# Folded score projection with a row offset, negated scores, and a compared tile and split end in the last graph

## The edit

Third layer: the weights of both projections are folded into one matrix in the setup, so that the scores are one projection of `h_t` times `h_t` itself; the part of the scores that depends on the row alone (a product of `h_t` with a column, and a constant) is worked out for each tile by eight products of one column and is given to ScalarE's relu as its bias. Such a term per row does not alter a softmax except through the relu. The tile of scores is written negated, with a minimum in place of the maximum, so that the accumulated minimum is the exponential's bias, and the exponential's scale is -1. The wait for the next graph's turned features moves from the second projection to the scores of tile 1. Last graph alone: in the fourth layer, the last of a head's eight tiles is made by one compare on VectorE, straight from PSUM, in place of a ramp on ScalarE and a minimum; the last mask products move into the head before the last, and their copy into the last head; VectorE closes the first half of the nodes and GpSimd the second, with a store for each half.

```diff
@@ -155,6 +155,7 @@
         ends = sb("ends", [P, T, 2 * HEADS])
         big_dst = sb("big_dst", [P, T, HEADS])
         neg_dst = sb("neg_dst", [P, T])
+        neg_last = sb("neg_last", [P, HEADS])
         beta = sb("beta", [P, T, HEADS])
         o1 = sb("o1", [P, HALF, C + 1])
...
@@ -179,8 +180,8 @@
         h0_parts = vp_sb[:, 0:3 * T * C].rearrange("p (k t c) -> p k t c", k=3, t=T)
         dense_max = h_t
         q_t = v_sb[:, 0:N]
-        k_t = v_sb[:, N:2 * N]
-        row_max = sb("row_max", [P, T])
+        qk_turned = v_sb[:, N:N + 2 * C].rearrange("p (i c) -> p i c", i=2)
+        offset = sb("offset", [P, T])
         neg_max = sb("neg_max", [P, T])
         row_sum = sb("row_sum", [P, T])
         o2 = sb("o2", [P, 2, C])
...
@@ -326,6 +328,10 @@
         COMPARED = 3
         RAMPS = T * (1 + HEADS) - COMPARED
+
+        def ramped(b):
+
+            return T if b + 1 < B else T - 1
         block = ctx.enter_context(nc.Block())
...
@@ -414,8 +420,12 @@
                 store_out(b)
             load_residual(B - 1, False)
             store_out(B - 2)
-            store_out(B - 1)
-            sp.wait_ge(stored, ZERO_ROWS + B * 16)
+
+            for half, ready, count in ((slice(0, HALF), last_half_ready, 2), (slice(HALF, T), x4_ready, B)):
+                sp.wait_ge(ready, count)
+                sp.sem_inc(requests_begun, 1)
+                sp.dma_start(out_d[B - 1][:, half, :], xres[:, half, :]).then_inc(stored, 16)
+            sp.wait_ge(stored, ZERO_ROWS + (B + 1) * 16)
         @block.gpsimd
...
@@ -445,9 +455,11 @@
                 pool.wait_ge(combined_ready, b + 1)
                 pool.sem_inc(gathers_begun, 1)
-                res = xres[:, :, :].rearrange("p t (h f) -> p t h f", h=HEADS)
-                n = all_out[:, :, :, 0:HD]
-                pool.tensor_tensor(n, n, recip[:, :, :].unsqueeze(3).broadcast_to([P, T, HEADS, HD]), ALU.mult)\
+                tiles = slice(0 if b + 1 < B else HALF, T)
+                count = tiles.stop - tiles.start
+                res = xres[:, tiles, :].rearrange("p t (h f) -> p t h f", h=HEADS)
+                n = all_out[:, tiles, :, 0:HD]
+                pool.tensor_tensor(n, n, recip[:, tiles, :].unsqueeze(3).broadcast_to([P, count, HEADS, HD]), ALU.mult)\
                     .then_inc(divided, 1)
                 pool.wait_ge(divided, b + 1)
                 pool.tensor_tensor(res, n, res, ALU.add).then_inc(x4_ready, 1)
...
@@ -682,22 +694,23 @@
                 turn(b, 1, 1)
                 if has_next:
                     next_turn_features(b + 1, NEXT_BANKS)
-                act.wait_ge(qk_done, b * 2 + 1)
-                act.activation(q_t, wide_e[0], ACT.Identity, bias=cols[:, 3:4], scale=SLOPE * SCORE_SCALE)\
-                    .then_inc(qk_ready, 1)
-                act.wait_ge(qk_done, b * 2 + 2)
-                act.activation(k_t, wide_e[1], ACT.Identity, bias=cols[:, 2:3]).then_inc(qk_ready, 1)
+                act.wait_ge(qk_done, b + 1)
+                act.activation(q_t, wide_e[0], ACT.Identity, bias=cols[:, 3:4]).then_inc(qk_ready, 1)
+                act.wait_ge(offsets_done, b + 1)
+                act.activation(offset[:, :], ps_m[:, 0:T], ACT.Identity, bias=cols[:, 5:6]).then_inc(act_own, own.one())
+                act.wait_ge(act_own, own.value)
                 for t in range(T + 1):
                     if t:
-                        act.wait_ge(neg_max_ready, b * T + t)
-                        act.activation(e_sb[(t - 1) % 2], e_sb[(t - 1) % 2], ACT.Exp, bias=neg_max[:, t - 1:t],
+                        act.wait_ge(masked_ready, b * T + t)
+                        act.activation(e_sb[(t - 1) % 2], e_sb[(t - 1) % 2], ACT.Exp, bias=neg_max[:, t - 1:t], scale=-1.0,
                                        accum_out=row_sum[:, t - 1:t]).then_inc(probs_ready, 1)
                     if t < T:
                         act.wait_ge(scores_done, b * T + t + 1)
                         if t >= 2:
                             act.wait_ge(masked_ready, b * T + t - 1)
-                        act.activation(e_relu[t % 2], wide_e[t % 2], ACT.Relu, scale=(1.0 - SLOPE) / SLOPE)\
+                        act.activation(e_relu[t % 2], wide_e[t % 2], ACT.Relu, bias=offset[:, t:t + 1],
+                                       scale=(1.0 - SLOPE) / SLOPE)\
                             .then_inc(relu_ready, 1)
                     if t == 0:
                         act.wait_ge(hp_done, b + 1)
...
@@ -731,7 +744,7 @@
                 split(b, 1, 0, 0)
                 ramps(b, 1, 0, range(2, 3))
                 split(b, 1, 0, 1)
-                ramps(b, 1, 0, range(3, T))
+                ramps(b, 1, 0, range(3, ramped(b)))
                 split(b, 1, 1, 0)
                 ramps(b, 1, 1, range(0, 3))
                 split(b, 1, 1, 1)
...
@@ -741,7 +754,7 @@
                         next_turn(b + 1, 1)
                         ramps(b, 1, head, range(3, T))
                     else:
-                        ramps(b, 1, head, range(0 if head > 1 else 3, T))
+                        ramps(b, 1, head, range(0 if head > 1 else 3, ramped(b)))
                     if has_next and head == AGG_COPY[0]:
                         next_turn(b + 1, 0)
                     if has_next and head - 2 in AGG_LINEAR:
...
@@ -1011,18 +1024,20 @@
                 keep_warm(3, ps_e[:, 0, :])
                 pe.wait_ge(h_t_ready, b * 6 + 4)
                 wide(wide_e[0], qk_w[:, 0, :], h_t).then_inc(qk_done, 1)
-                if has_next:
-
-                    pe.wait_ge(h0_t_ready, (b + 1) * 2 + 2)
-                wide(wide_e[1], qk_w[:, 1, :], h_t).then_inc(qk_done, 1)
-                pe.wait_ge(qk_ready, b * 2 + 2)
+                for t in range(T):
+                    last = pe.matmul(ps_m[:, t:t + 1], h_t[:, rows(t)], cols[:, 4:5], start=True, stop=True)
+                last.then_inc(offsets_done, 1)
+                pe.wait_ge(qk_ready, b + 1)
                 for t in range(T + 2):
                     if t < T:
+                        if has_next and t == 1:
+
+                            pe.wait_ge(h0_t_ready, (b + 1) * 2 + 2)
                         if t >= 2:
                             pe.wait_ge(masked_ready, b * T + t - 1)
                         for f in range(2):
                             o, c = wide_e[t % 2][:, f * 512:f * 512 + 512], slice(f * 512, f * 512 + 512)
-                            pe.matmul(o, q_t[:, rows(t)], k_t[:, c], start=True, stop=False)
+                            pe.matmul(o, q_t[:, rows(t)], h_t[:, c], start=True, stop=False)
                             last = pe.matmul(o, ident_big[:, :], far[:, parity, t, c], start=False, stop=True)
                         last.then_inc(scores_done, 1)
                     if t == 0:
...
@@ -1094,7 +1109,10 @@
                         if head and j == ALL_AFTER:
                             if head % 3 == 0:
                                 pe.wait_ge(all_ready, b * 3 + head // 3)
-                            values_of_all(head)
+                            if has_next or head < HEADS - 1:
+                                values_of_all(head)
+                            if not has_next and head == HEADS - 2:
+                                values_of_all(HEADS - 1)
                     last.then_inc(head_done, 1)
                     if head + 2 < HEADS:
                         spread_source(b, 1, head + 2)
...
@@ -1132,10 +1150,18 @@
             pe.wait_ge(setup_v, 9)
             pe.wait_ge(h0_t_ready, 2)
             for i in range(2):
-                pe.matmul(ps_m[:, i * C:i * C + C], ww_turned, qk_w[:, i, :], start=True, stop=True)
+
+                pe.matmul(ps_m[:, i * C:i * C + C], qk_w[:, i, :], ww_turned, start=True, stop=True)
                 last = pe.matmul(ps_m[:, 2 * C + i:2 * C + i + 1], qk_w[:, i, :], cols[:, 0:1],
                                  start=True, stop=True)
             last.then_inc(setup_pe, 1)
+            pe.wait_ge(setup_v, 10)
+            mq, mk, cq, ck = qk_turned[:, 0, :], qk_turned[:, 1, :], cols[:, 1:2], cols[:, 2:3]
+            folded = ps_m[:, 2 * C + 2:3 * C + 5]
+            pe.matmul(folded[:, 0:C], mq, mk, start=True, stop=True)
+            pe.matmul(folded[:, C:C + 1], mk, cq, start=True, stop=True)
+            pe.matmul(folded[:, C + 1:C + 2], mq, ck, start=True, stop=True)
+            pe.matmul(folded[:, C + 2:C + 3], cq.broadcast_to([P, P]), ck, start=True, stop=True).then_inc(setup_pe, 1)
             for j in range(1, T):
                 count_places(j)
                 if j + 2 < T:
...
@@ -1381,6 +1407,9 @@
                     .then_inc(dst_top_ready, 1)
                 if g == 0:
                     dve.tensor_scalar(neg_dst[:, :], ends[:, :, 1], -1.0, None, ALU.mult).then_inc(v_att, ch.one())
+                elif ramped(b) < T:
+                    dve.tensor_scalar(neg_last[:, :], ends[:, T - 1, H:2 * H], -1.0, None, ALU.mult)\
+                        .then_inc(v_att, ch.one())
```

(51 more changed lines are left out.)

## The computation

```python
def third_layer(feature, graph, W_w, W_b, Q_w, Q_b, K_w, K_b):      # D = 128
    h = einsum('bnd,ed->bne', feature, W_w) + W_b
    q = einsum('bnd,ed->bne', h, Q_w) + Q_b
    k = einsum('bnd,ed->bne', h, K_w) + K_b
    e = einsum('bnd,bmd->bnm', q, k) / sqrt(D)
    e = where(e >= 0, e, 0.2 * e)
    e = where(graph == 0, -1e9, e)
    return relu(einsum('bnm,bmd->bnd', softmax(e, axis=2), h))

def fourth_layer(h, adj, W, a):                                    # 8 heads of 16
    Wh = (h @ W) split in heads
    e = (Wh @ a[:16])[:, :, :, None] + (Wh @ a[16:])[:, :, None, :]
    e = where(adj == 0, -inf, e)
    e = where(e >= 0, e, 0.2 * e)
    return softmax(e) @ Wh

for layer in layers:
    x = x + layer(maximum(layernorm(x), 0))
```

## Baseline

| | us |
|---|---|
| time, median of three runs | 1741.23 (1736.72 to 1742.14) |
| profiled execution, its own time | 1740.27 |
| profiled execution, span | 1738.5 |
| TensorE busy (matmul) | 1450.2 (83%) |
| VectorE busy | 1384.5 (80%) |
| ScalarE busy | 1201.9 (69%) |
| GpSimd busy | 977.1 (56%) |
| chain that ended last | PE 43%, DVE 30%, ACT 19%, issue 6% |

### Profiler output for the unedited kernel

How to read it: one execution, slowest core, us unless ns; L and a number is a source line. 1 busy time by engine, 2 the same in 40 slices (tenths; PEclk the granted TensorE clock), 3 DMA queues, 4 the chain that set the end, 5 groups by cost and what they waited for, 6 DMA issues and landing times.

```text
span 1738.5 us, 35533 instructions
## 1 busy us (share of the span) xinstructions
PE 1450.2 (83%) x13765; PEld 1056.9 (61%) x13805; DVE 1384.5 (80%) x4118; ACT 1201.9 (69%) x1619; POOL 977.1 (56%) x922
## 2 busy tenths in 40 slices
PE   4976887988798987988788896988879897989975
PEld 2434665775566765775566764766657764766654
DVE  7855878998798878988798987988788865983486
ACT  6303478956698487965698577974698566974595
POOL 3777675675756576655755667665756757100000
PEclk9988998989998998989989898989989899989988
DMA  6442443232611334132611325123511224000000
GB/s 223 122 52 49 104 94 67 41 96 50 125 37 39 97 68 101 41 87 51 126 36 41 102 46 123 34 65 77 101 47 36 53 50 51 13 13 1 1 1 13
DMA packets 72619, 111.83 MB, mean 64 GB/s; under 512 B 16084, under 2 KB 50007, under 8 KB 72407
## 3 DMA queue, kind: packets, MB, share of 16 engines
q0 software_dynamic: 28416, 58.25, 19.2%
q1 hardware_dynamic: 43990, 50.95, 9.0%
HBM read 100.75 MB, written 8.39 MB: 63 GB/s over the span
## 4 chain that ended last, share of the span: by engine, by line
PE 43%; DVE 30%; ACT 19%; issue 6%; DMA 0%; POOLq 0%; ACTq 0%; POOL 0%; DVEq 0%; another core or an unknown queue 0%
ACT pos L631 7%; PE ps_a L1091 6%; DVE pos L1442 5%; PE ps_m L1052 5%; PE ps_e L1025 4%; ACT vp_sb L617 4%; PE ps_e L901 4%; DVE best_in L1218 3%; PE ps_a L981 3%; PE ps_m L1079 3%; PE ps_a L1044 3%; DVE gathered L1321 3%; ACT h L558 3%; DVE v_sb L1520 2%; DVE vp_sb L1435 2%
## 5 line engine op out<-in xcount | busy, mean ns | idle before, releaser
L456 POOL DMA_INDIRECT gathered<-feature_table,idx x792 | 849.2, 1072 | 420.5 <-issue 241.6
L631 ACT ACTIVATE pos<-ps_e,big_dst 128x1024 bf16<-128x1024 f32 x552 | 565.7, 1208 | 28.5 <-DVE pos L1450 15.2
L1442 DVE TENSOR_TENSOR pos<-pos,mask_t 128x1024 bf16<-128x1024 bf16 x512 | 325.7, 686 | 10.1 <-ACT pos L631 9.8
L1091 PEld LDWEIGHTS ps_a<-vp_sb,pos 128*128 128x128 bf16 x4096 | 212.4, 104 | 32.1 <-DVE pos L1442 18.5
L1091 PE MATMUL ps_a<-vp_sb,pos 128*128 128x102 bf16 x4096 | 227.4, 219 | 0.0
L450 POOL TENSOR_TENSOR all_out<-all_out,recip 128x1024 f32<-128x1024 f32 x8 | 15.5, 1934 | 306.7 <-DVE recip L1539 306.7
L1025 PE MATMUL ps_e<-v_sb 128*128 128x512 f32 x256 | 132.1, 597 | 11.3 <-ACT v_sb L689 9.6
L901 PE MATMUL ps_e<-h_t,src_bc 128*128 128x512 f32 x288 | 139.7, 607 | 0.0
L1488 DVE CUSTOM_DVE_ANT_0 pos<-ps_e,pos 128x1024 f32<-128x1024 f32 x64 | 78.1, 1220 | 76.4 <-ACT pos L700 74.1
L1052 PE MATMUL ps_m<-pos 128*128 128x128 f32 x1024 | 128.2, 279 | 8.5 <-DVE xres L1503 8.5
L1079 PE MATMUL ps_m<-vp_sb,mask_t 128*128 128x136 bf16 x1536 | 114.7, 232 | 18.0 <-DVE vp_sb L1435 18.0
(11 more groups left out here) (222 smaller groups left out, 2641.4 us busy)
## 6 DMA issues: line engine op xcount, KB each, us to landing
adj_sb<-in_adj SPq DMA_DIRECT2D x30, 1024.0 KB, 14.3
gathered<-feature_table,idx POOLq DMA_INDIRECT x792
xin<-in_x SPq DMA_DIRECT2D x8, 512.0 KB, 8.6
x<-in_x SPq DMA_DIRECT2D x8, 512.0 KB, 4.0
feature_table<-h SPq DMA_DIRECT2D x8, 512.0 KB, 5.8
out_x<-xres SPq DMA_DIRECT2D x8, 512.0 KB
pos<-in_adj SPq DMA_DIRECT2D x2, 1024.0 KB, 11.3
over_rows<-feature_table,over_idx POOLq DMA_INDIRECT x96, 5.3
```

The lines of the kernel that those rows point to most:

```text
L456: pool.indirect_dma_start(out=out, out_offset=None, in_=tables[parity], in_offset=bass.IndirectOffsetOnAxis(ap=index, axis=0)).then_inc(do ...
L631: act.activation(pos[:, head % 2, j, :], wide_e[head % 2 if g else 1], ACT.Relu, bias=big_dst[:, j, head:head + 1], scale=STEEP).then_inc( ...
L1091: last = pe.matmul(tiles_a[:, t, 0:6 * W], pos[:, head % 2, j, rows(t)], vp[1][:, j, head, :, :].rearrange("p k w -> p (k w)"), start=Fals ...
L1442: dve.tensor_tensor(here, here, mask_t[:, j, :], ALU.min).then_inc(pos_ready, 1)
```

## Measured

The kernel now needs 1.0% less time.

| | us |
|---|---|
| before, median (4 runs beside the changed kernel) | 1740.38 |
| after, median of 4 | 1721.37 (1720.83 to 1722.89) |
| ratio, 95% interval | 0.9896 [0.988, 0.9912] |
| span of the profiled execution, before and after | 1738.5 and 1719.1 |

The kernel is 19.0 us faster (15 to 21 us by the interval of the ratio). The next table lays the two traces side by side. Each row is the sum over the graphs of what one stretch lost in length; the stretches end at the start of the first product of the folded or first projection, the start of the first score, the start of the first maximum (after: minimum), the end of the last one, the layer's end, the end of the sum of the first and of the last head, and the end of the last reciprocal.

What follows compares the result with a forecast made beforehand. No single engine was taken to set the pace where the change acts, though ScalarE paced the last graph's heads. Third-layer start -9, scores -5, last graph -9.5 and setup +1.5 made -22 us: 1719 us, range 1707 to 1732.

Steps and rivals of the forecast that it cites:

- the negated scores: Third layer's score tiles: negation leaves the chain ahead of the exponential, some 0.17 us at each of 31 waits, -5 us.
- a loss of 1.5 us by the setup: Setup: one more round trip between TensorE and VectorE, +1.5 us.
- the last graph's heads: Last graph, fourth layer: seven ramps a head instead of eight on ScalarE, over six or seven heads, -6 us.
- the 3 us forecast for products moved out of the last head: Last head: with the other products done earlier, about 1 us is left between last minimum and sum, -3 us.
- Start of the third layer: Ahead of the scores: TensorE's idle and its latency go, 1.1 us a graph, -9 us.
- the feared case: Next graph's VectorE and GpSimd work fills the middle graphs, and TensorE's clock drops for scores: about 1748 us; slower 0.03.
- The other half of the feared case: TensorE, less loaded at the third layer's start, gets a lower clock for scores; whole case about 1748 us, slower 0.03.
- the doubled products: Head before the last, last graph: products moved there take back 1.5 us.
- The split closing: End of the last graph: the two closing operations halved between two engines, -2 us.

## Afterwards

### Why the prediction was right on the sum, and which of its terms were not

The main cause. The 19.0 us (ratio 0.9896 [0.988, 0.9912]) are two gains that add up. With the third layer's change alone the kernel took 1730.82 us, 9.6 us less than the kernel before; its core is that each graph's scores start 1.38 us earlier, as one projection and one copy to SBUF stand ahead of them in place of two. With the last graph's change alone it took 1731.73 us, 8.7 us less; its core is that ScalarE, which paced the heads, makes seven ramps of 1.01 us a head in place of eight. In this gain, 2.9 us are a stretch at half of TensorE's clock that the kernel before met in its last head and the changed kernel did not.

The forecast was 1719 us, a sum of -22; the measured time, 1721.37, lies in its range, but the sum was helped by errors that cancel. The 5 us forecast for the negated scores did not come. Against them stand a loss of 1.5 us by the setup that was not seen, 0.7 us more than forecast from the last graph's heads, and 0.9 us net from the layers' ends and the heads of the other graphs. And the 3 us forecast for products moved out of the last head came by luck: they were mostly the clock.

- Start of the third layer, forecast -9 us from TensorE's idle time of 1.1 us a graph behind the projections: right. The eight one-column products took 1.84 us, as estimated from half of the two projections, and the remaining copy hid behind them. The gain was 1.38 us a graph, 11.05 us in all, of which 0.13 went back in seven graphs. In the first graph all of it went back: VectorE was still busy with the next graphs' work when the first relu was ready, as the changed kernel's timeline shows.

```profile
206.98 1.11 ACT L712 ACTIVATE pos<-ps_e,offset 128x1024 f32<-128x1024 f32 x1 [2.05 <-PE ps_e L1041]
...
207.72 2.04 DVE L1347 TENSOR_TENSOR gathered<-gathered 128x768 f32<-128x768 f32 x4
...
210.01 1.22 DVE L1526 CUSTOM_DVE_ANT_0 pos<-ps_e,pos 128x1024 f32<-128x1024 f32 x1
```

  So the feared case, that side work fills the graph whatever the third layer does, was real in one graph of eight: 11.05 - 2.3 = 8.8 us were left. The other half of the feared case, a lower clock for the scores, did not come: from the first score to the last minimum TensorE was granted its full clock (1.00) in all eight graphs of the changed kernel.

- The negated scores, forecast -5 us: wrong. The step that failed counted each wait of the transposes for the exponential as time that a shorter chain gives back. A wait says which release came last at that instruction, not that the loop over the score tiles would turn faster: with the negation alone taken out of the kernel before, the waits stayed (31 of them, 47.7 us against 48.6). In a middle graph of the kernel before, the loop kept TensorE busy for 33.37 and ScalarE for 30.83 of 36.10 us:

```profile
1007.20:1043.30 36.10, 33.37 (x218) 23.85 (x221) 30.70 (x98) 30.83 (x45) 27.49 (x29) 1.00 0.24 52
```

  That run took 1739.83 us against 1740.43, no difference that can be measured, and its middle loops kept their 36.11 us. In the changed kernel, by a run with the scores written positive again, the negation is worth 1.4 to 2.0 us in the traces, and the loops of the changed kernel are no shorter than before (-0.3 us over eight graphs). A likely reason for both is the relu with a bias, which takes 1,108 ns there against 1,019 before; no run changed the relu alone. The Trainium skill's page "ScalarE: Activation LUTs", section "What ACT_TABLE_LOAD costs", puts each bias read from a column at about 93 ns more than an immediate one; the 89 ns of this trace agree.

- The heads of the last graph, forecast -6 us: right. With the eighth tile's compare alone the heads up to the last one became 6.2 us shorter (0.55 up to the first head's sum, 5.6 over six intervals), and the kernel 10.0, of which 2.9 are the clock in the last head. The minima no longer wait for ramps: 0.2 us before all of them in the changed kernel's page, 10.1 in the page before.

- The last products of the mask moved one head ahead, forecast -3 us in the last head and +1.5 back for the doubled products in the head before it. The step that failed took the 4.03 us between the last minimum and the last head's sum for products that a move takes away. Most of it was a stretch at half the clock (granted 0.50) in the last head of the kernel before, where the first 48 products took 4.26 us:

```profile
1716.81 1.03 PE L880 MATMUL ps_a<-identb,nothing 1*128 1x512 bf16 x2 [2.79 <-DVE v_sb L1520]
...
1717.77 4.26 PE L1091 MATMUL ps_a<-vp_sb,pos 128*128 128x102 bf16 x48
```

  At full clock 48 such products take 2.34 us. From the sum ahead to the last sum the kernel before took 9.13 us; with the compare alone, the products where they were and the clock at 1.00, it took 6.26. So 2.9 us were the clock, and moving the products gave 0.68 us of this head (5.58 in the changed kernel). It cost 1.57 us in the head before (8.08 against 6.51 with the compare alone): beside the compare the move lost 0.9 us. With the moved products and the split closing alone, and eight ramps a head, the kernel gained 5.5 us, and there the doubled products cost nothing, as TensorE had slack (7.94 us against 7.96). In the trace of either part alone the stretch at half the clock is gone, so the two gains, 10.0 and 5.5 us, do not add: together 8.7. What goes with it is TensorE's wait just ahead of this head's products. It was 2.8 us in the three traces in which the clock fell in this wait or right behind it (the kernel before, and the runs with the negated scores alone and with the third layer's change alone), and 1.1 to 1.2 us in the five in which it did not fall. How long the clock stayed down was not the same in the three: with the third layer's change alone the head took 7.82 us from sum to sum.

- The split closing, forecast -2 us: 1.4 us. GpSimd's two operations on half the nodes took 1.46 and 1.50 us, not half of the 1.93 and 2.16 that they took on all nodes, and VectorE's second one took 1.43 us where its first, of the same size, took 0.69. By the 1.29 us of VectorE's operations on 1,088 elements just ahead, with GpSimd idle, 512 elements would take some 0.6 us (an estimate), so the second one lost 0.8 us. GpSimd worked beside it, but also for 0.54 us of the first one's 0.69; no run took one of the engines away, so the cause is not shown. The Trainium skill's "GPSIMD Engine Reference", section "Specifications", says that GpSimd's SBUF interfaces are shared with VectorE and that instructions of VectorE with two SBUF inputs contend for them; the 1.43 us fit this, the 0.69 us do not show it.

- Setup, forecast +1.5 us: not seen. The first graph's third layer began at 201.0 us in the changed kernel; with the old setup it began anywhere between 198.9 and 203.3 us in the traces, so a term of this size is below the spread.

- Not forecast at all: the clock in the middle graphs. The last output products of the third layer ran at 0.54 to 0.56 in two graphs before and at full clock after (3.0 us gained), and a head of most middle graphs the other way round (the bulk of 2.8 us lost). They happened to cancel. That it need not is shown by the run with positive scores: 3.0 of its 4.1 us of loss were a stretch at clock 0.50 in the last graph. What decides where a stretch falls was not settled; in the third graph TensorE had waited 1.99 us just ahead in both kernels, and only in the kernel before was it lowered.

### What to carry to other kernels

A list of waits names the last release; before a term is booked for it, look whether an engine is full for the whole loop, as the busy time in a window tells. Of two changes to one tail, work out the second with the first already in: here the larger alone made the last graph 9.1 us shorter in the traces, the smaller 4.9 and both 9.6. Where a chain ends in products, read the granted clock of that stretch first: half the clock made 4.26 us of products that take 2.34 at full clock, and 2.9 us that the forecast had booked for moved products were the clock.

### What the runs showed of the hardware that was not expected

Two kernels that differ in one small operation per score tile, worth at most 2.0 us in the traces, differed by 4.1 us in time, since a stretch at half the clock met a head's products in one and not in the other: the same 48 products took 2.37 us at clock 1.00 and 4.26 us at 0.50. And of two tensor operations of VectorE on 512 elements, one behind the other with GpSimd at work beside most of both, the first took 0.69 us and the second 1.43; why they differ was not settled.
